# Layer 1 of a graph network: order of the indirect DMAs, and small operands in PSUM

**Trace summary.** How to read it: one execution, slowest core, us unless ns; L and a number is a source line. 1 busy time by engine, 2 the same in 40 slices (tenths; PEclk the granted TensorE clock), 3 DMA queues, 4 the chain that set the end, 5 groups by cost and what they waited for, 6 DMA issues and landing times. The chain is left out here.

```text
span 4833.3 us, 35304 instructions
## 1 busy us (share of the span) xinstructions
PE 2080.2 (43%) x7610; PEld 1471.9 (30%) x7610; DVE 3361.1 (70%) x9509; ACT 1204.3 (25%) x2584; POOL 3559.6 (74%) x3174
## 2 busy tenths in 40 slices
PE   4066666631222221224666676444444343333330
PEld 2033333321111111112444444344433233333320
DVE  7188888754555556556777777588888587777775
ACT  2033333311222222221222222222222222222222
POOL 7777777755777777776777777677777677777765
PEclk9588777865555555556666666655555555555555
DMA  7522232333333333332333333356555355455548
GB/s 281 224 65 89 82 91 79 91 122 88 101 92 100 95 98 102 91 86 62 66 63 62 65 66 65 69 141 141 138 132 131 84 138 109 105 121 117 112 93 336
DMA packets 396081, 530.44 MB, mean 110 GB/s; under 512 B 248681, under 2 KB 281498, under 8 KB 381146
## 3 DMA queue, kind: packets, MB, share of 16 engines
q0 software_dynamic: 166208, 97.04, 15.4%
q1 hardware_dynamic: 102458, 228.53, 14.5%
q10 hardware_dynamic: 127200, 202.61, 12.4%
HBM read 337.20 MB, written 190.72 MB: 109 GB/s over the span
## 5 line engine op out<-in xcount | busy, mean ns | idle before, releaser
L1270 POOL DMA_INDIRECT sums<-e_part,sum_at x392 | 621.4, 1585 | 182.9 <-issue 111.9
L1248 PE MATMUL e_psV<-e_V,e_same 128*128 128x33 f32 x1176 | 310.6, 354 | 336.0 <-ACT e_part L1994 294.8
L1404 PE MATMUL e_psB<-e_WB,e_hT 128*128 128x512 f32 x392 | 323.8, 922 | 241.9 <-DVE e_prod L1468 241.9
L288 PE MATMUL e_psT<-ident,e_h 128*128 128x128 f32 x294 | 100.5, 406 | 715.1 <-ACT e_h L1830 311.9
L1248 PEld LDWEIGHTS e_psV<-e_V,e_same 128*128 128x128 f32 x1176 | 269.8, 280 | 402.5 <-issue 291.3
L1250 PE MATMUL e_psV<-e_V,e_cross 128*128 128x33 f32 x1764 | 386.3, 354 | 0.0
L288 PE MATMUL e_psT<-ident,H 128*128 128x128 f32 x98 | 33.8, 448 | 773.9 <-ACT H L281 773.9
L1270 POOL DMA_INDIRECT square_sums<-e_part,square_at x196 | 309.1, 1577 | 72.0 <-issue 58.6
L1250 PEld LDWEIGHTS e_psV<-e_V,e_cross 128*128 128x128 f32 x1764 | 353.4, 279 | 0.0
L605 PE MATMUL e_psX<-e_WB,e_hT 128*128 128x425 f32 x392 | 251.5, 733 | 138.4 <-DVE e_prod L745 115.1
L913 POOL DMA_INDIRECT maxes<-e_new,max_at x196 | 223.5, 1140 | 93.6 <-issue 66.0
(11 more groups left out here) (312 smaller groups left out, 7886.9 us busy)
## 6 DMA issues: line engine op xcount, KB each, us to landing
H<-softmax ACTq DMA_DIRECT2D x33, 1632.0 KB, 8.1
softmax<-H ACTq DMA_DIRECT2D x1, 53312.0 KB, 146.3
e_nA<-maxes ACTq DMA_DIRECT2D x33, 1584.0 KB, 9.1
maxes<-zeros SPq DMA_DIRECT2D x49, 1056.0 KB, 6.0
sums<-zeros SPq DMA_DIRECT2D x49, 528.0 KB
e_keys<-keyT_src SPq DMA_DIRECT2D x98, 256.0 KB, 3.5
e_keys<-keyT_dst SPq DMA_DIRECT2D x98, 256.0 KB, 3.6
d_S<-square_sums SPq DMA_DIRECT2D x17, 792.0 KB, 9.1
```

The lines of the kernel that those rows point to most:

```text
L288: last = self.nc.tensor.transpose(psT[:, n, :], rows.rearrange("p a f -> p (a f)"), self.M.ident[:, :])
L1248: last = nc.tensor.matmul(psV[:, j, :], same[:, j, :], V[:, j, 0:width], start=True, stop=j == G - 1)
L1270: nc.gpsimd.indirect_dma_start(out=sums, out_offset=rows_at(at, G * g + j), in_=part[g % 2][:, j, :], in_offset=None, compute_op=ALU.add). ...
L1404: nc.tensor.matmul(psB[j % 2][:, :, :].rearrange("p f b -> p (f b)"), hT[:, 0, :], WB2[:, j, :, :].rearrange("p f b -> p (f b)"), start=Tr ...
```

**Starting point.**

| what | value |
|---|---|
| time, median of 3 runs | 4838.95 us (4832.16 to 4841.31) |
| profiled execution, own time / span | 4835.07 us / 4833.3 us |
| busy share of the span | GpSimd 74%, VectorE 70%, TensorE 43%, ScalarE 25% |
| layer 1: first and last scatter of maxima start at | 1162.5 us, 2198.1 us |
| layer 1: scatters L913, 196 of them | 223.5 us, mean 1140 ns |
| layer 1: gathers of state L908, 196 | 191.4 us, mean 977 ns |
| layer 1: VectorE waiting for `e_old` at L1008 | 347.2 us, 50 times |
| layer 1: GpSimd waiting for `e_new` (merge) | 26.9 us, 6 times |
| layer 2: gathers L1363, 196 of one side | 200.1 us, mean 1021 ns |

**Task.**

```python
def layer1(x, rol, col, edge_attr, W1, b1, W2, b2):       # the layer whose order changes
    e_feat = concatenate([x[rol], x[col], edge_attr], axis=-1)
    h = relu(e_feat @ W1 + b1)
    v = h @ W2 + b2
    x_cand = segment_max(v, col, num_segments=n)
    return maximum(x_cand, x)
...
# layer 2: msg = einsum over 16 bases; nei = segment_sum(a * msg, dst); self loop of the last edge
h = maximum(_layernorm(x), 0.0); x = x + layer0(h, ...)   # softmax over the edges of a node
h = maximum(_layernorm(x), 0.0); x = x + layer1(h, src, dst, edge_attr_32, ...)
h = maximum(_layernorm(x), 0.0); x = x + layer2(h, ...)
h = maximum(_layernorm(x), 0.0); x = x + layer3(h, ...)
```

**Modification.** GpSimd's queue of layer 1 is put in another order: for each pair of a group its two scatters, four softmax gathers of the group three ahead, then the pair's two state gathers of the next group. Softmax gathers run three groups ahead instead of two at the start, in the same two buffers. In layers 1 and 2 some small operands are allocated in PSUM or copied there once: `lower`, `ones`, `bias0`, `share`, `sumb` and the norm's `total` and `rstd` in layer 1; the keys of `dst`, `best`, `total` and `rstd` in layer 2.

```diff
@@ -239,9 +239,13 @@
 class Norm:
 
 
-    def __init__(self, nc, M, sb, sem, n):
+    def __init__(self, nc, M, sb, sem, n, small=None):
         self.nc, self.M, self.n = nc, M, n
-        self.total, self.ssq, self.root, self.rstd = (sb(k, [P, n]) for k in ("total", "ssq", "root", "rstd"))
+        self.ssq, self.root = (sb(k, [P, n]) for k in ("ssq", "root"))
+        if small is None:
+            self.total, self.rstd = (sb(k, [P, n]) for k in ("total", "rstd"))
+        else:
+            self.total, self.rstd = small[:, 0:n], small[:, n:2 * n]
         self.diff, self.sq, self.normed, self.h = (sb(k, [P, n, F]) for k in ("diff", "sq", "normed", "h"))
         self.centred, self.squared, self.summed, self.rooted, self.scaled, self.h_ready = (sem(k) for k in NORM_SEMS)
 
@@ -824,11 +828,9 @@
         den = sb("den", [P, 2 * G])
         den1 = sb("den1", [P, 2 * G])
         inv = sb("inv", [P, 2 * G])
-        share = sb("share", [P, 2 * G, SLOTS])
         num = sb("num", [P, 2 * G, SLOTS, F])
         half = sb("half", [P, 2 * G, 2, F])
         sumn = sb("sumn", [P, 2 * G, F])
-        sumb = sb("sumb", [P, 2 * G, F])
         attr = [sb(f"attr{u}", [P, G, F]) for u in range(2)]
         hT = sb("hT", [P, 3, P])
         hidden = sb("hidden", [P, 2, P])
@@ -845,6 +847,12 @@
         psH = ps("psH", [P, 2, P])
         psV = ps("psV", [P, G, F])
         psM = ps("psM", [P, P])
+        psP = ps("psP", [P, 2 * P + 4 * G + 2 * G * SLOTS + F])
+        lower, ones = psP[:, 0:P], psP[:, P:2 * P]
+        lo = 2 * P + 4 * G
+        share = psP[:, lo:lo + 2 * G * SLOTS].rearrange("p (a q) -> p a q", q=SLOTS)
+        bias0 = psP[:, lo + 2 * G * SLOTS:]
+        sumb = ps("sumb", [P, 2 * G, F])
 
         x_in = [sem(f"x_in{u}", True) for u in range(2)]
         state_in = [sem(f"state_in{j}", True) for j in range(G)]
@@ -853,7 +861,7 @@
         attr_free, attr_clear = sem("attr_free"), sem("attr_clear")
         keys_in = {k: [sem(f"keys_{k}_in{u}") for u in range(2)] for k in ("src", "dst")}
         keys_free = sem("keys_free")
-        norm = Norm(nc, M, sb, sem, 2 * G)
+        norm = Norm(nc, M, sb, sem, 2 * G, psP[:, 2 * P:2 * P + 4 * G])
         gaps_ready, fade_ready, at_ready = sem("gaps_ready"), sem("fade_ready"), sem("at_ready")
         hT_psum, hT_ready = sem("hT_psum"), sem("hT_ready")
         hidden_psum, hidden_ready, out_ready = sem("hidden_psum"), sem("hidden_ready"), sem("out_ready")
@@ -913,33 +921,32 @@
                     nc.gpsimd.indirect_dma_start(out=slots(M.maxes, SLOTS), out_offset=rows_at(M.max_at, G * g + j),
                                                  in_=new[j // 2][:, j % 2, :], in_offset=None).then_inc(state_out[j], 16)
 
-            def chain(g, ahead):
-                pool.wait_ge(at_ready, g + 1)
-                for n in range(2):
+            def next_states(g, n):
+                if live(g):
+                    pool.wait_ge(at_ready, g + 1)
                     wait(pool, state_out[2 * n], 16 * g)
                     wait(pool, state_out[2 * n + 1], 16 * g)
                     pool.nop(nofuse=True)
                     gather_state(g, (2 * n, 2 * n + 1))
-                    ahead(2 * n, 2 * n + 2)
+
+            gather_x(0, range(2 * G))
+            gather_x(1, range(2 * G))
+            pool.wait_ge(norm.centred, 1)
+            pool.nop(nofuse=True)
+            gather_x(2, range(2 * G))
+            for n in range(2):
+                next_states(0, n)
+            for g in range(NG):
+                if live(g + 3):
+                    pool.wait_ge(norm.centred, g + 2)
+                    pool.nop(nofuse=True)
                 for n in range(2):
                     pool.wait_ge(merged, 2 * g + n + 1)
                     pool.nop(nofuse=True)
                     scatter_state(g, (2 * n, 2 * n + 1))
-                    ahead(4 + 2 * n, 6 + 2 * n)
-
-            gather_x(0, range(2 * G))
-            gather_x(1, range(2 * G))
-            for g in range(NG + 1):
-                if live(g + 2):
-                    pool.wait_ge(norm.centred, g + 1)
-                    pool.nop(nofuse=True)
-                    ahead = lambda a, b: gather_x(g + 2, range(a, b))
-                else:
-                    ahead = lambda a, b: None
-                if live(g - 1):
-                    chain(g - 1, ahead)
-                else:
-                    ahead(0, 2 * G)
+                    if live(g + 3):
+                        gather_x(g + 3, range(G * n, G * n + G))
+                    next_states(g + 1, n)
             for j in range(G):
                 pool.wait_ge(state_out[j], 16 * NG)
 
@@ -1033,7 +1040,7 @@
                 s.sync()
                 s.done(nc.vector.tensor_tensor(sumn[:, :, :], half[:, :, 0, :], half[:, :, 1, :], ALU.add))
                 s.sync()
-                s.done(nc.vector.tensor_tensor(sumb[:, :, :], sumn[:, :, :], along(M.bias0[:, :], 2 * G), ALU.add))
+                s.done(nc.vector.tensor_tensor(sumb[:, :, :], sumn[:, :, :], along(bias0, 2 * G), ALU.add))
                 s.sync()
                 s.done(nc.vector.tensor_tensor(M.at(None, g), M.at(None, g), sides(sumb[:, :, :]), ALU.add))
                 s.sync()
@@ -1047,14 +1054,14 @@
                     for j in range(G):
                         at = one_col(G * g + j)
                         s_last = nc.vector.scalar_tensor_tensor(
-                            hits[:, G * n + j, :], keys[k][:, u, j, :], M.key[k][:, at], M.lower[:, :],
+                            hits[:, G * n + j, :], keys[k][:, u, j, :], M.key[k][:, at], lower,
                             ALU.is_equal, ALU.mult, accum_out=M.rank[k][:, at])
                 s.done(s_last)
                 for n, k in enumerate(("src", "dst")):
                     for j in range(1, G):
                         at = one_col(G * g + j)
                         last = nc.vector.scalar_tensor_tensor(
-                            seen[n][j - 1][:, :, :], keys[k][:, u, 0:j, :], M.key[k][:, at], along(M.ones[:, :], j),
+                            seen[n][j - 1][:, :, :], keys[k][:, u, 0:j, :], M.key[k][:, at], along(ones, j),
                             ALU.is_equal, ALU.mult, accum_out=M.before[k][:, at])
                 last.then_inc(keys_free, 1)
 
@@ -1120,6 +1127,8 @@
             nc.vector.sem_inc(keys_free, 2)
             for k in ("src", "dst"):
                 s.done(nc.vector.memset(M.before[k][:, :], 0.0))
+            for to, value in ((lower, M.lower), (ones, M.ones), (bias0, M.bias0)):
+                s.done(nc.vector.tensor_copy(to, value[:, :]))
             s.sync()
             states(0, 0, 0)
             shares(0, 0)
@@ -1297,7 +1306,6 @@
         MX = [sb(f"MX{u}", [P, 2 * G, SLOTS, W]) for u in range(2)]
         top2 = sb("top2", [P, 2 * G, 2, W])
         top = sb("top", [P, 2 * G, W])
-        best = sb("best", [P, 2 * G, F])
         bases_in = sb("bases_in", [P, NB, F])
         WB2 = sb("WB2", [P, G, F, NB])
         keys = sb("keys", [P, 2, G, P])
@@ -1326,6 +1334,9 @@
         psQ = ps("psQ", [P, 3, G, F])
         psC = ps("psC", [P, G, NB + F])
         psV = ps("psV", [P, G, W])
+        psP = ps("psP", [P, T + 4 * G + 2 * G * F])
+        own_key = psP[:, 0:T]
+        best = psP[:, T + 4 * G:].rearrange("p (a f) -> p a f", f=F)
 
         landed, part_ready = sem("landed", True), sem("part_ready")
         x_in = [sem(f"x_in{u}", True) for u in range(2)]
@@ -1333,7 +1344,7 @@
         types_in = [sem(f"types_in{u}") for u in range(2)]
         keys_free, types_free, ones_ready = sem("keys_free"), sem("types_free"), sem("ones_ready")
         w2_in, w2_ready = sem("bases_in"), sem("bases_weights")
-        norm = Norm(nc, M, sb, sem, 2 * G)
+        norm = Norm(nc, M, sb, sem, 2 * G, psP[:, T:T + 4 * G])
         hT_psum, hT_ready = sem("hT_psum"), sem("hT_ready")
         onehot_ready, CR_psum, CR_ready = sem("onehot_ready"), sem("CR_psum"), sem("CR_ready")
         hats_ready, bases_ready, bases_used = sem("hats_ready"), sem("bases_ready"), sem("bases_used")
@@ -1498,7 +1509,7 @@
                 weigh(g, u, 2)
                 dve.wait_ge(keys_in[u], 16 * (i + 1))
                 wait(dve, sums_ready, g)
-                equal_keys(nc, M.key["dst"], g, keys[:, u, :, :], same, cross).then_inc(keys_free, 1)
+                equal_keys(nc, own_key, g, keys[:, u, :, :], same, cross).then_inc(keys_free, 1)
                 weigh(g, u, 3)
                 dve.wait_ge(gate_ready, g + 1)
                 s.sync()
@@ -1508,6 +1519,7 @@
                 dve.wait_ge(V_ready, g + 1)
 
             s.done(nc.vector.memset(WB2[:, :, :, :], 0.0))
+            s.done(nc.vector.tensor_copy(own_key, M.key["dst"][:, :]))
             nc.vector.memset(V[:, :, :], 1.0).then_inc(ones_ready, 1)
             dve.wait_ge(ones_ready, 1)
             dve.wait_ge(w2_in, 16 * G)
```

**Outcome.** Change in run time: -0.47%.

The changed kernel takes 4813.53 us (median of 5 runs, 4811.79 to 4816.06) beside 4835.08 us for the kernel before (5 runs): a ratio of 0.9953, 95% interval 0.9940 to 0.9967. That is 21.6 us less, where 48 us were forecast. The profiled executions have spans of 4810.0 and 4833.3 us, 23.3 us apart.

The account below looks back on a forecast made before the run. The prediction took GpSimd to set layer 1's pace, then a 20.7 us loop through the matmuls once its DMAs got cheaper. Sum: 4839 - 38 (layer 1) - 10 (layer 2) = 4791 us, range 4764 to 4820.

Parts of the forecast that it names:

- In layer 1 GpSimd sets the pace: Layer 1: GpSimd's indirect DMAs, 1.03 us each with 0.35 us between, were said to set the 21.60 us group period.
- The scatter stretched to 1.71 us: Layer 1, a group's second scatter: PSUM operands would save 0.7 us, bringing GpSimd with cheaper gathers to about 20.5 us.
- The wait of VectorE for `e_old`: Layer 1: fixed distances between scatter and state gather in the new order would remove this wait, 7 us a group.
- The period would be 20.8 us: Layer 1: the group period would become about 20.8 us, 0.8 us less over 48 groups.
- 20.7 us loop: Layer 1: from e_biased through states, norm, transposes and matmuls back to e_biased, 20.7 us needed whatever GpSimd does.
- the strongest way to the other side: Layer 1: a new 20.9 us loop from last softmax gather could grow to about 22 us, kernel 4858 us; slower 0.09.
- The rise by reads from PSUM: Layer 1, inside the new loop: PSUM reads might add 0.04 us to each of some 25 VectorE operations.
- Layer 1 was sized at 38 us: Layer 1: the shorter group period over 48 groups would save 38 us.
- its two ends: Layer 1, start and tail: counted as even, one more group of chain without gathers between against one shrinking early wait.
- Layer 2, 10 us: Layer 2: the gather beside the key comparisons would lose 0.2 us over 48 groups, 10 us.

**Why the prediction had the direction right and the gain more than twice too large.**

The forecast was 4791 us, 48 us less than before; measured were 4813.5 us, 21.6 us less. The main cause of the outcome: in layer 1 a loop of waits between GpSimd and VectorE sets the pace, not GpSimd's own work, and the new order only exchanged a loop of 21.59 us for one of 21.28 us. A loop is here a chain of instructions, each started as soon as the one before allows, that leads back to the same instruction one group of four edge columns later; the period of a group cannot be shorter. The softmax gathers fetch rows for a later group, so GpSimd can issue them in any gap. Two kernels that cut these loops by moving two of the eight softmax gathers of a group to another gap show it: in the new order 4777.0 us instead of 4813.5, in the old order (operands in PSUM) 4773.3 us instead of 4826.0. And with the operands in PSUM but the old order, GpSimd's cheaper DMAs left layer 1 at 21.65 us a group (21.66 before).

- "In layer 1 GpSimd sets the pace" was the step that failed. It was read from 1.03 us for a DMA and 0.35 us from the end of one to the next, and that look had a reason: GpSimd's own work was only some 0.2 us shorter than the period. But GpSimd idled 0.5 us ahead of one scatter in nearly every group where 0.3 is usual. Those 0.2 us were its wait for VectorE's merge of the gathered maxima. The circle runs from the state gather (the gather of the present maxima) to the first merge, the second merge, the scatter and back to the state gather. It takes 2.55 + 11.85 + 0.79 + 6.40 = 21.59 us, the whole period, and has no idle time inside.
- The scatter stretched to 1.71 us beside VectorE's 1.22 us multiply would shrink to the 0.99 us of its neighbours: right. Scatters fell from a mean of 1.14 to 0.99 us, and in layer 1's stretch GpSimd's busy time fell by 38.8 us. The step from there to the period failed: the time turned into a wait for the merge, 64.7 us in all.
- The wait of VectorE for `e_old`, the gathered maxima, 7 us a group, would go: it went, and in mid-stage 6.3 us a group came back as a wait for the matmuls of `psV`. It was worth nothing by itself: the kernel with the old order and its loop cut keeps 265 us of it and took 4773.3 us.
- The period would be 20.8 us because of a 20.7 us loop over norm, transposes and matmuls back to `e_biased`, the addition behind the matmuls. This loop was sized rightly for the changed kernel, but it was not the longest: behind `e_biased` VectorE still waited 0.50 us for the softmax rows, so at a period of 21.27 us the matmul loop needed about 20.8. It has no fixed length, though: in the old order with the loop cut, `e_biased` waited 0.2 us for `psV` at a period of 20.4 us. There the matmuls of `psV` took 0.66 us instead of 1.12, and the granted clock from 1600 to 1700 us was 0.59 instead of 0.52 (0.5 is the lower of TensorE's two levels, 1.2 GHz). So 20.7 was a figure of the lower clock.
- What the prediction called the strongest way to the other side was the right loop with a wrong length. Last softmax gather, landing, states to second merge, scatter and gathers was put at 20.9 us, and it is 21.28. The two parts on VectorE and the landing were right (2.64 and 11.44 us); "scatter and the next gathers, 6.8 us" left out most of the 0.79 us from the merge's end to the scatter and measures 7.2. It stood beside a forecast period of 20.8 us and was left out of the sum, when it was in truth the longest circle of the changed kernel. The rise by reads from PSUM, put at 0.04 us for each of some 25 operations, did not come: the multiply takes 1.22 us with `share` in either memory, and the part on VectorE measured 11.44 us where 11.5 was counted.
- Layer 1 was sized at 38 us and gave 11.8: 14.5 us in its 48 steps, less 2.7 us at its two ends, which had been counted as even. The new order alone, with the operands in SBUF, gave 12.3 us in the whole kernel. So the gain of layer 1 came from the order, for a reason that the forecast did not have (the new loop happened to be 0.3 us shorter than the old one), and not from the cheaper DMAs. That its sign was right there is luck.
- Layer 2, 10 us, was right in mechanism and size: 9.1 us. The gather beside the comparisons fell from 1.15 to 0.94 us. There GpSimd hardly waited for VectorE (0.6 us in the whole layer before the change), so the cheaper gathers shortened the layer.

Cheaper DMAs of GpSimd paid here only where no loop was longer than its work. With the softmax gathers split six and two behind the two pairs' scatters, operands in SBUF cost 21.00 us a group and operands in PSUM 20.60. GpSimd's mean DMAs with SBUF (1.09 and 0.98 us for the softmax gathers of `src` and `dst`, 1.00 for the scatters and 0.95 for the state gathers, four of each, with 0.31 us between) add up to 21.0 us, so in that kernel its own work is the pace. With PSUM the same sum is 20.5 us. Whether the 0.1 us that is left there is the matmul loop is not shown.

The gather under the multiply took 1.56 us with both inputs in SBUF and 0.95 us with one in PSUM. The Trainium skill, page "SBUF — State Buffer", section "Who interferes with whom", says that a VectorE instruction with two SBUF inputs contends with a GpSimd instruction that reads SBUF, and that one with at most one SBUF input, outside VectorE's 2-port modes, does not. The trace agrees. The same section of the Trainium skill infers that making descriptors needs the write side only, so that `tensor_tensor` would not hold up a DMA. For these indirect DMAs it does, by the 1.56 us.

**What to carry to other kernels.**

Before an engine is called the bound, close the circles: take an instruction and the same one a period later, and follow what each instruction between them waited for. Leave out every link whose follower could have started earlier and did not. If a circle through a second engine is left with no slack, cheaper work on the first engine alone buys nothing. A look at the idle time that is a little longer than usual (0.51 beside 0.30 us), once per group, shows where the circle enters. Two circles can lie close together (21.4 us of GpSimd's own work under a loop of 21.59 us here), so that the busier engine looks like the bound. What counts for a queue of independent and dependent work is how much independent work stands inside the circle. Moving two gathers of 1.27 us from one gap to another was worth 36 to 53 us here.

**What the runs showed of the hardware.**

- From the end of a VectorE operation to the start of the waiting indirect DMA on GpSimd the trace shows 0.79 us (merge at 1625.16 to 1625.38, scatter at 1626.17), in the old and in the new order, against 0.30 us between two DMAs that wait for nothing.
- An operand in PSUM cost VectorE nothing in the multiply: 1.22 us for 128x1024 with `share` in either memory.
- An indirect DMA on GpSimd that began while a VectorE operation with both inputs in SBUF was under way ended 0.8 to 0.9 us behind the end of that operation. The scatter under the multiply of the kernel before began 0.84 us ahead of the multiply's end and ended 0.87 us behind it (1.71 us instead of 0.99). With six and two gathers, the one with 0.74 us left of the multiply (operands in SBUF) ended 0.82 us behind it (1.56 us instead of 0.95), and the one with 0.45 us left of the addition behind the multiply (operands in PSUM) 0.83 us behind it (1.28 us). In layer 1 of the seven kernels, from 1175 to 2125 us, this held for all of some 300 DMAs that began at least 0.12 us into such an operation and at least 0.2 us ahead of its end, and every DMA of more than 1.1 us began inside such an operation.
- An operation with both inputs in SBUF that begins just behind the DMA does not stretch it. With six and two gathers and the operands in SBUF, this one kept its 0.95 us beside two of them:

```profile
1611.66 0.95 POOL L902 DMA_INDIRECT e_ST<-softmax,node_dst  x1 [0.30 <-issue]
1611.75 0.42 DVE L1035 TENSOR_TENSOR e_sumb<-e_sumn,bias 128x256 f32<-128x256 f32 x1
1612.21 0.43 DVE L1037 TENSOR_TENSOR X<-X,e_sumb 128x256 f32<-128x256 f32 x1
```
